# Decoder layer with attention and routed experts: loads of maxima issued by ScalarE, ranks one step later, placement and a turn of normed x moved within their steps

**Profile.** One profiled execution on the slowest core, in us unless ns is written; L12 is line 12 of the kernel. 1 busy time (PEld: TensorE's weight loads), 2 busy tenths in 40 slices (PEclk: granted clock), 3 DMA queues, 4 the chain that ended last, 5 costly groups with the idle time before them and its releaser, 6 DMA issues.

```text
span 750.7 us, 12394 instructions
## 1 busy us (share of the span) xinstructions
PE 623.4 (83%) x4408; PEld 524.0 (70%) x4408; DVE 490.3 (65%) x1017; ACT 343.3 (46%) x666; POOL 333.1 (44%) x321
## 2 busy tenths in 40 slices
PE   3586998988986788888889640999999999999991
PEld 2465887877774644555555430899999999999991
DVE  5686687796797545776756430477877777777630
ACT  4565563751633023353524310456555555665540
POOL 1234424233240051122352764245766868677665
PEclk9798999999999579998987855799999999999996
DMA  8301404855338746663661612405263452621123
GB/s 272 99 7 48 115 29 125 270 161 140 86 73 214 168 102 141 153 149 101 170 178 33 208 45 81 146 1 156 29 167 90 102 164 28 167 26 19 19 30 42
DMA packets 63197, 81.68 MB, mean 109 GB/s; under 512 B 10283, under 2 KB 47926, under 8 KB 63136
## 3 DMA queue, kind: packets, MB, share of 16 engines
q1 hardware_dynamic: 53920, 73.08, 34.7%
q0 software_dynamic: 9216, 7.81, 7.3%
HBM read 48.27 MB, written 34.36 MB: 110 GB/s over the span
## 4 chain that ended last, share of the span: by engine, by line
PE 42%; issue 5%; DMA 4%; DVE 4%; SPq 4%; POOL 3%; ACT 1%; POOLq 0%; DVEq 0%; ACTq 0%
PE w_bank L1649 16%; PE l_scores L101 10%; PE w_bank L101 5%; PE a_shared L1573 3%; DMA l_hi<-md 2%; POOL out L1378 2%; PE a_out L1556 2%; SPq L208 2%; PE a_turned L1538 2%; PE l_scores L1615 1%; PE a_shared L1593 1%; PE a_turned L1524 1%; DVE l_nm L275 1%; DMA w_rows<-disp 1%; PE l_scores L261 1%
## 5 line engine op out<-in xcount | busy, mean ns | idle before, releaser
L1649 PE MATMUL w_bank<-w_w2h,l_hi 128*108 128x256 f32 x384 | 108.5, 283 | 0.6 <-POOL l_lo L1367 0.5
L1649 PE MATMUL w_bank<-w_w2h,l_lo 128*108 128x256 f32 x384 | 107.7, 280 | 0.0
L1649 PE MATMUL w_bank<-w_w2l,l_hi 128*108 128x256 f32 x384 | 107.6, 280 | 0.0
L1367 POOL TENSOR_TENSOR l_lo<-w_v,l_hi 128x324 fp32r<-128x324 f32 x64 | 56.3, 879 | 91.7 <-ACT l_hi L1463 91.7
L1420 ACT ACTIVATE a_pr<-a_turned 128x1024 f32<-128x1024 f32 x48 | 49.2, 1024 | 88.4 <-PE a_turned L1538 88.4
L275 DVE TENSOR_REDUCE l_nm<-l_scores 128x4 f32<-128x1024 f32 (+1 forms) x48 | 58.5, 1218 | 37.9 <-PE l_scores L261 37.2
L1378 POOL DMA_INDIRECT out<-w_y,w_to x48 | 75.9, 1582 | 13.3 <-issue 9.9
L1802 DVE SCALAR_TENSOR_TENSOR w_v<-w_th,l_scores 128x324 f32<-128x324 f32 x86 | 42.3, 491 | 49.9 <-ACT w_th L1457 48.6
L1457 ACT ACTIVATE w_th<-l_scores 128x324 f32<-128x324 f32 x86 | 38.1, 442 | 68.6 <-PE l_scores L101 67.7
L1649 PEld LDWEIGHTS w_bank<-w_w2h,l_hi 128*108 128x108 f32 x384 | 66.0, 172 | 1.1 <-issue 1.1
L1463 ACT ACTIVATE l_hi<-w_v 128x324 fp32r<-128x324 f32 x128 | 60.4, 472 | 12.1 <-DVE w_v L1802 11.1
(11 more groups left out here) (233 smaller groups left out, 1710.5 us busy)
## 6 DMA issues: line engine op xcount, KB each, us to landing
w_s<-in_L_ffn_w SPq DMA_DIRECT2D x14, 1024.0 KB, 5.0
l_lo<-kd SPq DMA_DIRECT2D x32, 200.0 KB
l_hi<-qd SPq DMA_DIRECT2D x32, 192.0 KB
disp<-c_blank SPq DMA_DIRECT2D x8, 658.1 KB
w_rows<-disp SPq DMA_DIRECT2D x8, 658.1 KB
kd<-l_qkh SPq DMA_DIRECT2D x16, 256.0 KB, 4.6
vd<-m_vf SPq DMA_DIRECT2D x4, 1024.0 KB, 6.8
qd<-l_qkh SPq DMA_DIRECT2D x16, 256.0 KB, 3.7
```

The lines of the kernel that those rows point to most:

```text
L1367: pool.tensor_tensor(hl[:, g % 3, half(1)], v[:, n % 4, :], hh[:, g % 3, half(1)].bitcast(F32), ALU.subtract)\
L1649: mm = pe.matmul(eb[t // 2][0:SP_, (t % 2) * D:(t % 2 + 1) * D], a[:, g % 3, s], w2_piece(b, f), start=f == 0 and t % 2 == 0 and n == 0, s ...
```

**Timings so far.**

| what | value |
|---|---|
| time, median of 3 runs (lowest to highest) | 755.97 us (755.29 to 756.68) |
| the profiled execution: its time, its span | 752.37 us, 750.7 us |
| busy: PE, DVE, ACT, POOL | 623.4, 490.3, 343.3, 333.1 us |
| chain that ended last: DMA `l_hi<-md` | 2% of the span |
| issue of the two loads of maxima on SP | 0.77 us |
| issue of the four piece loads ahead of them on SP | 2.8 us |
| granted clock, 360 to 380 us and 380 to 400 us | 1.00 and 0.72 |

**Task.**

```python
x = x + mixer(layernorm(x))                     # projections, conv, scan
x = x + attention(layernorm(x), ctx, ctx)       # 16 heads of 16, causal
x = x + experts(layernorm(x))                   # 8 experts, top 2

# attention, per batch row and head
scores = where(causal, q @ k.T / 4, -inf)
out = softmax(scores) @ v

# experts
probs = softmax(xf @ router_w.T)
k_probs, k_idx = top_k(probs, 2)                # then normalised to sum 1
rank = cumsum(onehot(k_idx.flat), axis=0) - 1   # place in the expert's queue
keep = rank < 641
h = silu(buf @ w1)                              # buf: kept tokens by expert
out = combine(h @ w2, k_probs)
```

**Change tried.** The loads of maxima move from SyncE's program to ScalarE's, into every third step behind the exponentials; the stores' semaphore becomes two, one for even and one for odd groups. TensorE's ranks move from the end of step 25 to step 26, behind the transposed scores. VectorE's placement moves from the end of its step to the front. TensorE's second turn of normed x moves behind the weighing. The gates and the sends stand one step earlier. Some semaphores are merged (`rc` into `po`, `tok` into `xb`, `st` into the engine's own chain).

```diff
-def load_maxima(sp, A, lead, md, g):
-    sp.wait_ge(A["md"], 16 * (g + 1))
+def load_maxima(eng, A, lead, md, g):
+    eng.wait_ge(A[f"md{g % 2}"], 16 * (g // 2 + 1))
     for e in range(2):
         at = 64 * e + 3 * HD
-        sp.dma_start(lead.q3[g % ITEMS][at:at + 2, :, :].bitcast(F32),
+        eng.dma_start(lead.q3[g % ITEMS][at:at + 2, :, :].bitcast(F32),
...
-    CHOOSE, RANKS, PLACE, WEIGHTS, SEND = 24, 25, 26, 29, 30
+    CHOOSE, RANKS, PLACE, WEIGHTS, SEND = 24, 26, 26, 28, 29
...
# SyncE
                     if g + 2 < GR:
                         lay(sp, A, M, lead, qd, kd, g + 2)
-                    load_maxima(sp, A, lead, md, g)
...
# ScalarE
                     if t < NS:
                         exps(t)
+                    if t % 3 == 1 and 2 <= (t + 2) // 3 < GR:
+                        load_maxima(act, A, lead, md, (t + 2) // 3)
...
# TensorE
                     if t < NS:
                         turned(t)
+                    if due(t, RANKS) is not None:
+                        ranks(due(t, RANKS))
                     if u < NS:
                         scores(pe, A, lead, u)
                     if batch_due(t, PROJECT) is not None:
                         project(batch_due(t, PROJECT))
-                    for j in range(2):
-                        if due(t, TURN[j]) is not None:
-                            x3_turn(due(t, TURN[j]), j)
+                    if due(t, TURN[0]) is not None:
+                        x3_turn(due(t, TURN[0]), 0)
                     if due(t, LOGITS) is not None:
                         logits(due(t, LOGITS))
-                    if due(t, RANKS) is not None:
-                        ranks(due(t, RANKS))
                     if 1 <= t <= NS:
                         weigh(t - 1)
+                    if due(t, TURN[1]) is not None:
+                        x3_turn(due(t, TURN[1]), 1)
...
# VectorE
                     u = t + LEAD
+                    if due(t, PLACE) is not None:
+                        place(due(t, PLACE))
                     if u < NS:
                         maxima(dve, A, lead, u)
...
                     if due(t, WEIGHTS) is not None:
                         gates(due(t, WEIGHTS))
-                    if due(t, PLACE) is not None:
-                        place(due(t, PLACE))
```

More of the change, by code:

```diff
@@ L214, in store_maxima @@
     sp.wait_ge(A["mx"], g + 1)
-    sp.dma_start(md.rearrange("(g c) (t j q) -> g j (c t) q", c=16, t=2, q=32)[g], lead.mt[g % 2][:, :]).then_inc(A["md"], 16)
-def load_maxima(sp, A, lead, md, g):
-    sp.wait_ge(A["md"], 16 * (g + 1))
+    sp.dma_start(md.rearrange("(g c) (t j q) -> g j (c t) q", c=16, t=2, q=32)[g], lead.mt[g % 2][:, :]).then_inc(A[f"md{g % 2}"], 16)
+def load_maxima(eng, A, lead, md, g):
+    eng.wait_ge(A[f"md{g % 2}"], 16 * (g // 2 + 1))
     for e in range(2):
         at = 64 * e + 3 * HD
-        sp.dma_start(lead.q3[g % ITEMS][at:at + 2, :, :].bitcast(F32),
+        eng.dma_start(lead.q3[g % ITEMS][at:at + 2, :, :].bitcast(F32),
                      md.rearrange("(g n e p) t -> g e n p t", n=2, e=2, p=4)[g, e]).then_inc(A[f"m_in{g % 2}"], 16)
@@ L286, in turn_maxima @@
     own.settled()
-    ge(dve, A["md"], 16 * (g - 1))
+    ge(dve, A[f"md{g % 2}"], 16 * (g // 2))
     dve.transpose(lead.mt[g % 2][:, :], mx[:, :, :].rearrange("q n c -> q (n c)").bitcast(F32)).then_inc(A["mx"], 1)
@@ L1335, in divide @@
                 def divide(g):
-                    pool.wait_ge(A["po"], g + 1)
-                    pool.wait_ge(A["rc"], g + 1)
+                    pool.wait_ge(A["po"], 2 * g + 2)
                     ge(pool, A["o"], g)
@@ L1345, in scatter @@
                     if n == 0:
-                        pool.wait_ge(S["tok"], 1)
+                        pool.wait_ge(S["xb"], 1)
                         pool.wait_ge(R["si"], i + 1)
@@ L1383, in _ @@
                 pool.iota(x3[:, :, TOK:TOK + 1].bitcast(U32), [[P, NT], [1, 1]], base=0, channel_multiplier=1)\
-                    .then_inc(S["tok"], 1)
+                    .then_inc(S["xb"], 1)
                 for i in range(NBLK):
@@ L1546, in weigh @@
                     if s == 0:
-                        ge(pe, A["po"], g)
+                        ge(pe, A["po"], 2 * g - 1)
                         pe.wait_ge(A[f"v_in{b % 2}"], 16 * (b // 2 + 1))
@@ L1699, in invert @@
                     dve.transpose(po[:, :, :, :].rearrange("p h j r -> p (h j r)"), obank[:, :]).then_inc(A["po"], 1)
-                    dve.wait_ge(A["po"], g + 1)
-                    dve.reciprocal(rc[:, :, :], po[:, :, :, HD]).then_inc(A["rc"], 1)
+                    dve.wait_ge(A["po"], 2 * g + 1)
+                    dve.reciprocal(rc[:, :, :], po[:, :, :, HD]).then_inc(A["po"], 1)
                 def turn_back(g):
@@ L1709, in x2 @@
                 def x2(b):
-                    dve.wait_ge(S["xb"], b // 2 + 1)
+                    dve.wait_ge(S["xb"], b // 2 + 2)
                     dve.wait_ge(S["y"], b + 1)
@@ L1718, in statistics @@
                     for t in (2 * j, 2 * j + 1):
-                        dve.bn_stats(st[:, t, :], tile(x_sb, TPB * i + t)).then_inc(S["st"], 1)
+                        step(dve.bn_stats(st[:, t, :], tile(x_sb, TPB * i + t)))
                     if j == 1:
-                        dve.wait_ge(S["st"], TPB * (i + 1))
+                        settled()
                         variance_and_mean(dve, own, S["ve"], st, mom, ve, slice(0, TPB))
```

**Estimate beforehand.** TensorE was taken to bound the attention stage, about 271 to 426 us, stalling on waits. Terms: 5 (loads) - 2 (ScalarE's issue) + 4 (ranks' stops) + 5 (clock) + 1 (second turn) = 13 us, so 743 us, range 736 to 753.

**Outcome.** The kernel now needs 1.5% less time.

The kernel after takes 745.12 us as a median of four runs, where before took 756.33 us on the same chips. One of the four runs, at 758.23 us, was disturbed and is left out of the ratio, which is 0.9848, with a 95% interval from 0.9825 to 0.9871: by it the kernel takes 11.5 us less. The two profiled executions differ by less, 750.7 us of span before and 743.8 us after, because the profiled one of before (752.37 us) was faster than any of the four runs behind its median.

A forecast was written before the change was run, and what follows sets the result against it.

The forecast's parts named there:

- The ranks: TensorE's stops of 2.73 and 2.2 us ahead of the ranks go, some 4 us; 5 us more from the clock behind.
- the low clock: Behind the ranks' stops eight weighing matmuls take 1.01 instead of 0.57 us; estimated cost 3 and 4 us, 5 back.
- The loads of maxima: On ScalarE's queue, no longer behind 0.8 MB of pieces, loads land about 2 us earlier, giving back some 5 us.
- The price on ScalarE: ScalarE's issue of the loads (0.77 us for two on SyncE) costs 2 us of their gain where ScalarE is tight.
- The second turn of normed x: On TensorE, placed behind the weighing, it hides about 0.5 us of waiting three times: 1 us net.
- The strongest way to a slower kernel: Load waits for exponentials two steps before use, 1.3 us late in 14 groups: 18 us, 761 us; chance of slower 0.08.

**Why the prediction was right in its time and wrong in its parts.**

The time was forecast as 743 us, within 736 to 753, and 745.12 us was measured: 11.5 us less than before, where 13 were forecast. **The main cause is the ranks' move.** With the ranks, the placement, the gates and the sends moved and nothing else, the kernel took 744.82 us, 11.9 us less than before (7.6 to 16.1).

- **The ranks** were priced at 9 us: 4 us for TensorE's stops ahead of them and 5 us for the half clock behind. The mechanism held, and 9 us lies within the interval measured, whose middle is 3 us higher. Standing at the end of step 25, TensorE waited for VectorE's top-2 work, 2.7 us in one block and 2.2 us in another. Moved behind the next transposed scores, the ranks find that work done. The five attention steps at and behind the two stops got 11.7 us shorter by the move. With the stops left in place but partly filled by 48 small matmuls each, the same steps got 8.1 us shorter, and the kernel took 3.0 us less (0.8 to 5.4). Both show that the low clock was a real part of the cost; in the steps it was the larger part, in the kernel's time that is not shown. The prediction put the low clock at 7 us and expected 5 back; at its own rows (1.01 and 0.57 us for the same matmuls, over 7 and 12 us) the estimate would be 8.3 us. The granted clock from 385 to 400 us tells the same:

```profile
385.00:400.00 15.00, 12.12 (x91) 7.14 (x90) 9.37 (x32) 4.60 (x7) 3.25 (x4) 0.63 0.44 114
```

```profile
385.00:400.00 15.00, 13.29 (x152) 7.82 (x149) 13.74 (x43) 6.82 (x9) 5.14 (x7) 1.00 0.29 85
```

These are the kernel before and the kernel after; the columns are the stretch, its length, busy us of PE, PE's weight loads, DVE, ACT and POOL, granted clock, DMA share and GB/s. 0.63 is a mean of time at 2.4 and at 1.2 GHz. TensorE is busy for 12.12 and 13.29 us, but before it issues 91 matmul instructions in that time and after it issues 152. The Trainium skill, "TensorE: Matmul & The Clock Gate", section "What's actually happening", says that the default state is throttled and activity releases the throttle. The kernel with filled stops agrees: from 348 to 356 us its granted clock was 1.00, where before had 0.57.

- **The loads of maxima** were priced at 5 us of gain less 2 us of ScalarE's time, 3 us net. This step failed. Moved alone, the loads changed the kernel's time by nothing clear of noise (1.6 us slower, from 1.4 us faster to 4.6 us slower), and a gain of 3 us lies outside; put back to SyncE in the new kernel, they left it at 745.85 us, a ratio of 0.9849 (0.9791 to 0.9907) where the whole change has 0.9848. The expected 2 us of earlier landing did not come. On ScalarE the loads were issued 3.7 us after the issue of their group's store, on SyncE 3.4 us after it (means of 12 groups), because in ScalarE's program they wait for the step that they stand in, instead of for the issue of the pieces. And from issue to the waiting matmul they took 4.2 to 5.9 us on ScalarE's queue, and 3.9 to 4.2 us on SyncE's. Where a load did come in time, TensorE waited for the pieces of k instead, in the very next instructions: 4.9 us of waits for maxima became 3.3 us for maxima and 3.3 us for k between 298 and 425 us. With nearly idle DMA engines (a busy share of 0.06) two such loads of 8 KB took 1.9 us, so the transfers beside them are the likely reason for the rest; no run kept the 0.8 MB of pieces away from a load.

- **The price on ScalarE** was not where the prediction put it. The issue takes 0.54 us for two loads, and runs beside the exponential. But ScalarE must wait for the store of the maxima first, 1.5 us in the last group, and with the loads gone from SyncE's program, nothing holds the last 2.3 MB of expert weights behind them. The last load then took 5.94 us, and the granted clock was 0.50 from 404 to 412 us. Steps 43 to 46 took 16.3 us instead of 10.3. Keeping the weights back until that load had landed let it land in 1.9 us, and brought those steps to 13.5 us and the kernel to 742.49 us, a ratio of 0.9814 (0.9757 to 0.9871). That overlaps the interval of the whole change, so a gain in time is likely and not shown.

- **The second turn of normed x** was to give 1 us. With and without it the ratio was 0.9849 and 0.9843; it cannot be told.

- **The strongest way to a slower kernel** had the load landing 1.3 us late in every group, 18 us in all, with 3.9 us of landing. On ScalarE's queue 4.2 to 5.9 us were measured, but the case did not come true. It took the load to be issued at the end of the exponential. It is issued at its start, 1.0 us earlier, and in most groups that was enough: TensorE waited 4 times for a load of maxima between 298 and 425 us, 3.3 us together.

That the sum came within 2 us of the time measured is in part luck: by the middle of each interval the ranks gave 3 us more than forecast, and the loads and the turn 4 us less. Ranks, placement, gates and sends were moved together, so what the last three gave by themselves is open.

**What to carry to other kernels.**

Where one engine needs another's result inside a steady pipeline, try to put the consumer a step later: here that took away two stops of 2.2 and 2.7 us on TensorE and the half clock behind them, for 11.9 us. Count the low clock behind a stop as a cost of its own: filling the stops and leaving them in place gave 3.0 us. Before a small transfer is moved to another queue, ask which bulk transfer it shares the DMA engines with, when the new queue would issue it, and whether the consumer's next instruction waits for that bulk. Here the load was issued no sooner, TensorE waited for the bulk instead, and no gain was seen. And an in-order queue also holds things back: taking a wait out of it releases whatever stood behind, here 2.3 MB of weights, straight into the way of the transfer that was moved.

**What the runs showed of the hardware.**

- Two small loads (8 KB each) on ScalarE's queue landed 1.9 us after the start of their issue when the DMA engines' busy share was 0.06. They took 6.2 us from the start of their issue to the end of TensorE's wait while 2.3 MB issued by SyncE were under way, at a share of 0.97. A queue of its own did not shield the load here. The Trainium skill, "DMA: Bandwidth & Descriptors", section "Issuing engines are not separate DMA queues", says that transfers run on the same 16 DMA engines and interleave, whichever engine started them, and that issuing on several engines saves only issue time. The traces agree: beside the pieces, the loads took 4.2 to 5.0 us from issue to the waiting matmul on ScalarE's queue and 3.9 to 4.2 us on SyncE's.
- ScalarE issued its two loads in 0.54 us at 308.30, 0.01 us after the start of a 1.02 us exponential: issuing ran beside the arithmetic.
- 48 matmuls of 128x128 by 128x32 in bf16 took 1.35 us, 0.028 us each, and the granted clock was 1.00 from 390 to 400 us, over a stop of which 0.93 us stayed idle. The eight weighing matmuls behind it took 0.64 us, where in before, behind the unfilled stop, they took 1.08 us.
